# First attention: written-out engine programs, one part per group, and a chunk's output work split over units and groups

## The edit

The programs of TensorE, ScalarE and GpSimd in the first attention lose their hardware loops: all steps are written out. One part is made per step, in steps 1 to 18, where there were one, two or three in steps 1 to 11; ScalarE makes it after the step's second unit where it came after the whole step. What stood between the loops is put into the steps: the out projection of chunk c into steps 12, 20 and 28 (TensorE's turns before unit 0, ScalarE's copy after unit 1, the product before unit 2, VectorE's residual and statistics after unit 3), the reciprocal square root before GpSimd's next step, the norm in the next step's unit 1, and the gate scores two steps after the projection in the same four places. TensorE's wait for the gate weights moves from the end to step 4. A semaphore that nothing waits for is removed. What is computed stays the same.

```diff
@@ -264,12 +264,9 @@
         OUT_LAG = 4
-        OUT_AT = [(c + 1) * ITERS // CHUNKS + OUT_LAG for c in range(CHUNKS - 1)]
+        OUT_AT = {(c + 1) * ITERS // CHUNKS + OUT_LAG: c for c in range(CHUNKS - 1)}
         PIECES = [(b, a) for b in range(BATCH) for a in range(PARTS)]
-        PARTS_AT = {1 + n: PIECES[n + 2 * PARTS:n + 2 * PARTS + 1] for n in range(5)}
-        PARTS_AT.update({6 + n: PIECES[2 * n + 11:2 * n + 13] for n in range(5)})
-        PARTS_AT[11] = PIECES[21:]
-        FAR = OUT_AT[0]
+        PARTS_AT = {1 + n: piece for n, piece in enumerate(PIECES[2 * PARTS:])}
         SETUP = 9
@@ -477,24 +473,14 @@
 
-                for it in range(FAR):
+                for it in range(ITERS + LAG):
+                    if it - 1 in OUT_AT:
+                        rstd(1, OUT_AT[it - 1])
                     step(it // 2, it % 2)
                     if it < CHUNKS:
                         add_bias(0, it, bo_b[0])
-                    for b, a in PARTS_AT.get(it, ()):
-                        if a < PARTS - 1:
-                            leave(0, b, a)
-                for c in range(CHUNKS - 1):
-                    if c:
-                        with pool.Fori(OUT_AT[c - 1] // 2, OUT_AT[c] // 2) as h:
-                            step(h, 0)
-                            step(h, 1)
-                    rstd(1, c)
-                with pool.Fori(OUT_AT[-1] // 2, ITERS // 2) as h:
-                    step(h, 0)
-                    step(h, 1)
-                step(ITERS // 2, 0)
-                step(ITERS // 2, 1)
+                    if it in PARTS_AT and PARTS_AT[it][1] < PARTS - 1:
+                        leave(0, *PARTS_AT[it])
 
@@ -662,7 +648,7 @@
                 def step(h, p):
-                    k, v = back(h, p, 1), back(h, p, LAG + 1)
+                    it, k, v = 2 * h + p, back(h, p, 1), back(h, p, LAG + 1)
                     for j in range(JH):
@@ -677,26 +663,16 @@
                             save_pkT(0, *k)
-
-                for it in range(FAR):
-                    step(it // 2, it % 2)
-                    for b, a in PARTS_AT.get(it, ()):
-                        part(0, b, a)
-                for c in range(CHUNKS - 1):
-                    if c:
-                        with act.Fori(OUT_AT[c - 1] // 2, OUT_AT[c] // 2) as h:
-                            step(h, 0)
-                            step(h, 1)
-                    if c:
-                        save_rowsT("gates", c - 1)
-                        save_logits(c - 1)
-                    save_rowsT("out0", c)
-                with act.Fori(OUT_AT[-1] // 2, ITERS // 2) as h:
-                    step(h, 0)
-                    step(h, 1)
-                save_rowsT("gates", CHUNKS - 2)
-                save_logits(CHUNKS - 2)
-                for it in range(ITERS, ITERS + 4):
+                        if j == 1 and it in PARTS_AT:
+                            part(0, *PARTS_AT[it])
+                        if j == 1 and it in OUT_AT:
+                            save_rowsT("out0", OUT_AT[it])
+                        if j == 1 and it - 2 in OUT_AT:
+                            save_rowsT("gates", OUT_AT[it - 2])
+                        if j == 3 and it - 2 in OUT_AT:
+                            save_logits(OUT_AT[it - 2])
+
+                for it in range(ITERS + 4):
                     step(it // 2, it % 2)
@@ -867,7 +843,7 @@
 
-            def beside(use, c):
+            def turn_beside(use, c):
 
@@ -876,6 +852,9 @@
                 turn_rows(use, c)
+
+            def beside(use, c):
+                turn_beside(use, c)
                 product(use, c)
@@ -1029,8 +1008,16 @@
                 def step(h, p):
-                    s, k, v, t = back(h, p, LAG), back(h, p, 1), back(h, p, LAG + 1), back(h, p, LAG + 2)
+                    it, s, k, v, t = 2 * h + p, back(h, p, LAG), back(h, p, 1), back(h, p, LAG + 1), back(h, p, LAG + 2)
                     for j in range(JH):
+                        if j == 0 and it in OUT_AT:
+                            turn_beside("out0", OUT_AT[it])
+                        if j == 2 and it in OUT_AT:
+                            product("out0", OUT_AT[it])
+                        if j == 0 and it - 2 in OUT_AT:
+                            turn_beside("gates", OUT_AT[it - 2])
+                        if j == 2 and it - 2 in OUT_AT:
+                            product("gates", OUT_AT[it - 2])
                         if live(h):
@@ -1049,21 +1036,10 @@
 
-                for it in range(FAR):
+                for it in range(ITERS + 1):
+                    if it == OUT_LAG:
+                        pe.wait_ge(route_in, 16 * 4)
                     step(it // 2, it % 2)
-                for c in range(CHUNKS - 1):
-                    if c:
-                        with pe.Fori(OUT_AT[c - 1] // 2, OUT_AT[c] // 2) as h:
-                            step(h, 0)
-                            step(h, 1)
-                    if c:
-                        beside("gates", c - 1)
-                    beside("out0", c)
-                with pe.Fori(OUT_AT[-1] // 2, ITERS // 2) as h:
-                    step(h, 0)
-                    step(h, 1)
-                beside("gates", CHUNKS - 2)
-                step(ITERS // 2, 0)
                 pe.wait_ge(pkT_saved[0], ITERS)
@@ -1115,7 +1091,6 @@
             attention0()
-            pe.wait_ge(route_in, 16 * 4)
             beside("out0", CHUNKS - 1)
@@ -1389,13 +1364,15 @@
                 def step(h, p):
+                    it = 2 * h + p
                     for j in range(JH):
                         lists0(h, p, j)
+                        if j == 3 and it in OUT_AT:
+                            add_attention(0, OUT_AT[it])
+                        if j == 1 and it - 1 in OUT_AT:
+                            normalize(1, OUT_AT[it - 1])
 
                 for it in range(ITERS + 4):
-                    if it in OUT_AT:
-                        add_attention(0, OUT_AT.index(it))
-                        normalize(1, OUT_AT.index(it))
                     step(it // 2, it % 2)
```

More of the change, by code:

```diff
@@ L180, in build @@
         thr_step, thr_done = sem("thr_step"), sem("thr_done")
-        mask_go, masked = sem("mask_go"), sem("masked")
+        masked = sem("masked")
         max_done = sem("max_done")
@@ L429, in masks @@
                     pool.wait_ge(st_done[0], n - JH + 1)
-                pool.sem_inc(mask_go, 1)
                 for qt in range(KT):
```

## What the kernel has to compute

```python
x = x + _L0_attn_ref(_layernorm(x), ...)   # 16 heads of 8, top 27 scores of each row kept
x = x + _L0_ffn_ref(_layernorm(x), ...)    # top-1 of 16 experts, limited capacity
x = x + _L1_attn_ref(_layernorm(x), ...)   # 16 heads, rotary positions
x = x + _L1_ffn_ref(_layernorm(x), ...)    # 128 -> 512 -> 128, relu

# in _L0_attn_ref, after Q, K, V = proj(...):
scores = jnp.einsum('bhqd,bhkd->bhqk', Q, K) / math.sqrt(D)
thresh = jax.lax.top_k(scores, U)[0][..., -1:]
scores = jnp.where(scores < thresh, -jnp.inf, scores)
attn = jax.nn.softmax(scores, axis=-1)
context = jnp.einsum('bhqk,bhkd->bhqd', attn, V)
return context.transpose(0, 2, 1, 3).reshape(B, L, Dm) @ Wo.T + bo

# in _L0_ffn_ref, the first step:
logits = tokens @ gate_w.T
```

## Baseline

| | |
|---|---|
| measured | 997.86 us, median of 3 (994.87 to 1001.28) |
| profiled execution | 1001.56 us, span 999.7 us, mean granted TensorE clock 0.863 |
| TensorE (PE) matmul busy | 731.6 us, 73% |
| VectorE (DVE) busy | 707.5 us, 71% |
| ScalarE (ACT) busy | 580.4 us, 58% |
| GpSimd (POOL) busy | 425.7 us, 43% |

### Profiler output for the unedited kernel

One profiled execution on the slowest core, in us unless ns is written; L12 is line 12 of the kernel. 1 busy time (PEld: TensorE's weight loads), 2 busy tenths in 40 slices (PEclk: granted clock), 3 DMA queues, 4 the chain that ended last, 5 costly groups with the idle time before them and its releaser, 6 DMA issues.

```text
span 999.7 us, 18984 instructions
## 1 busy us (share of the span) xinstructions
PE 731.6 (73%) x4912; PEld 419.4 (42%) x4912; DVE 707.5 (71%) x2378; ACT 580.4 (58%) x1693; POOL 425.7 (43%) x703
## 2 busy tenths in 40 slices
PE   6567867776687786877777777309737789989978
PEld 3233434333343343433434443209613445545546
DVE  6688897885999996999997994303556645555462
ACT  6567777766687874877775774002214456655521
POOL 4146446434545463454633636154176433341130
PEclk9777897778889976999996997559968899999999
DMA  2250100010000010010010110026211222222001
GB/s 78 72 171 16 34 27 26 13 35 18 13 29 24 14 38 12 14 40 15 21 42 10 34 42 24 22 66 185 70 37 44 77 82 70 72 74 72 17 1 43
DMA packets 46937, 44.77 MB, mean 45 GB/s; under 512 B 4748, under 2 KB 34444, under 8 KB 46872
## 3 DMA queue, kind: packets, MB, share of 16 engines
q1 hardware_dynamic: 44568, 37.74, 12.3%
q0 software_dynamic: 2304, 6.29, 2.3%
HBM read 33.01 MB, written 11.01 MB: 44 GB/s over the span
## 4 chain that ended last, share of the span: by engine, by line
DVE 31%; PE 24%; issue 17%; DMA 9%; POOL 8%; SPq 6%; ACT 6%; POOLq 0%; ACTq 0%; DVEq 0%
DVE rest L1273 6%; DMA ring<-parts_d 6%; DVE top L1254 5%; DVE top L1268 5%; DVE top L1261 4%; DVE top L1279 4%; SPq L331 4%; ACT sign L651 3%; PE ps L1017 2%; POOL drop L433 2%; PE ps L950 2%; PE ps L1151 2%; DMA parts_d<-hT 2%; PE ps L955 2%; PE ps L951 2%
## 5 line engine op out<-in xcount | busy, mean ns | idle before, releaser
L651 ACT ACTIVATE sign<-s_sb,top 128x256 bf16<-128x256 f32 x512 | 253.5, 496 | 72.1 <-DVE top L1254 70.3
L433 POOL TENSOR_SCALAR drop<-s_sb,thr 128x256 bf16<-128x256 f32 x256 | 230.5, 921 | 124.5 <-DVE thr L1328 124.5
L950 PE MATMUL ps<-sign,far_b 128*128 128x512 bf16 x256 | 109.1, 426 | 88.4 <-DVE top L1279 60.6
L982 PE MATMUL ps<-pkT,sel 128*128 128x512 bf16 x256 | 105.6, 412 | 30.7 <-ACT pt_sb L632 17.0
L1254 DVE MAX8 top<-s_sb 128x8 f32<-128x256 f32 x256 | 95.0, 411 | 38.9 <-ACT s_sb L661 38.9
L1336 DVE TENSOR_REDUCE row_max<-ps 128x4 f32<-128x1024 f32 x64 | 78.3, 1224 | 56.1 <-PE ps L970 54.2
L955 PE MATMUL ps<-ring 128*128 (+1 forms) x512 | 108.8, 298 | 0.0
L951 PE MATMUL ps<-ones_b,low_b 128*128 128x512 bf16 x256 | 108.5, 424 | 0.0
L985 PE MATMUL ps<-ring 128*128 (+1 forms) x512 | 107.4, 293 | 0.0
L1273 DVE MATCH_REPLACE8 rest<-top,ps 128x256 f32<-128x256 f32 x256 | 103.9, 411 | 0.0
L1268 DVE MAX8 top<-ps 128x8 f32<-128x256 f32 x256 | 95.8, 414 | 5.1 <-PE ps L955 5.0
(11 more groups left out here) (156 smaller groups left out, 1275.3 us busy)
## 6 DMA issues: line engine op xcount, KB each, us to landing
ring<-parts_d SPq DMA_DIRECT2D x192, 48.0 KB
ring<-parts_d SPq DMA_DIRECT2D x64, 144.0 KB
parts_d<-hT SPq DMA_DIRECT2D x96, 64.0 KB, 2.6
ring<-in_w SPq DMA_DIRECT2D x16, 256.0 KB, 2.9
ring<-in_w POOLq DMA_DIRECT2D x16, 256.0 KB, 4.5
dispatched<-zero_rows SPq DMA_DIRECT2D x1, 1280.0 KB, 7.6
xg<-dispatched SPq DMA_DIRECT2D x4, 320.0 KB, 5.4
expert_out<-y_sb SPq DMA_DIRECT2D x16, 80.0 KB, 2.4
```

The lines of the kernel that those rows point to most:

```text
L433: ins = nc.gpsimd.tensor_scalar(drop[:, j, qt, :], s_sb[:, p, u, :], thr[:, p, u:u + 1], None, ALU.is_lt)
L651: ins = nc.scalar.activation(sign[:, r, j % 2, qt, :], s_sb[:, p, u, :], ACT.Sign, scale=-1.0, bias=top[:, p, u, 8 * r + 7:8 * r + 8], acc ...
L950: nc.tensor.matmul(out, far_b[:], sign[:, r, j % 2].rearrange("p q n -> p (q n)"), start=True, stop=False, skip_group_check=True)
```

## On the chip

Faster: a run takes 5.4% less time than it did.

The changed kernel takes 944.62 us (median of 4; 940.85 to 947.34) where the kernel before took 999.44 us (median of 4) beside it: a ratio of 0.9455, 95% interval 0.9403 to 0.9507. Its profiled execution took 947.34 us, its span 945.5 us.

A forecast was written before the change was run, and what follows sets the result against it. The prediction took VectorE to set the pace in the first attention, at 16.17 us between two choices of thresholds. Its terms summed as 997.9 - 23 - 23 - 2 + 4 = 954 us, range 942 to 970 us.

The forecast's parts named there:

- the two main terms: First attention: ten front passes at 2.3 us give 23 us, and the three chunk breaks give about 23 us.
- new short waits: Six TensorE insertions waiting for a row copy, and the 1.04 us reciprocal square root before three masks: 4 us lost in all.
- VectorE sets the pace, and a step of the front has room down to the pace of the later ones.: First attention: VectorE sets the pace; front passes take 18.5 us each, against 16.17 us between 255 and 390 us.
- The part copy comes late, and holds up the masks, which hold up the scores.: Front: GpSimd idles 7.82 us for ScalarE's part copy, delaying masks and scores; VectorE lacks scores 22.1 us in ten waits.
- Ten steps at 2.3 us are 23 us.: Front: copying the part in a pass's second unit saves 18.5 - 16.2 = 2.3 us in each of ten passes.
- The three breaks cost 33.6 us above a steady step, of which 23 go.: Chunk breaks of 28.2, 28.0 and 25.9 us: 33.6 us above three steady passes; VectorE's own 3.6 us each stay.
- About 2 us at the end: First step after the loop: the last gate scores no longer stand ahead of it, perhaps 2 us gained.
- The rival, that written-out programs cost 2.3 us per step by their code,: Code fetch slows the front, so 20 passes leaving loops each gain 2.3 us: 1022 us; slower by over 1% given 0.02.

## Afterwards

### Why the prediction was right

The prediction was 954 us in a range of 942 to 970; the kernel took 944.62 us. Direction, mechanism and the two main terms held; the gain was put at 44 us, and between the first and the last thresholds of the attention it was 54 us. Of the 10 us between them, the front gave 3.4 more than forecast, the breaks 1.1, and the other intervals 5.6, where the new short waits hardly came. (The front is the ten first intervals between two choices of thresholds by VectorE; the breaks are the three intervals with a chunk's residual and statistics.)

The main cause is two queues in which short work stood behind long waits. The larger is the place of ScalarE's copy of a bfloat16 part: with that copy alone put back behind the whole step the changed kernel takes 974.9 us, 30.3 us more than 944.6. The other is the output work of a chunk, done in one block while all engines drained: with it left in blocks, the loops written out and the part copy moved as in the change, the kernel takes 965.5 us, 20.9 us more. Writing the programs out brings nothing by itself: alone it takes 997.7 us, a ratio of 1.0014 (0.9985 to 1.0042) to the kernel before.

**VectorE sets the pace, and a step of the front has room down to the pace of the later ones.** Right. The front went from 18.5 to 15.85 us per step.

**The part copy comes late, and holds up the masks, which hold up the scores.** Right, and shown by the copy alone. Put back, it runs in one such step at 113.70 us, behind a copy that waited 2.33 us for TensorE; GpSimd's masks start at 115.52 though the thresholds were ready at 112.71; ScalarE's next copy of scores waits for the masks, and VectorE waits 1.98 us for that copy. In the changed kernel the masks start right with the thresholds. The Trainium skill, in "Perfetto Trace Analysis", section "Sequencer Loop", has an engine's sequencer read the next instruction and push it into a queue, and the instruction then wait for its semaphores. ScalarE's order in this trace agrees, with the part copy starting only after the copy that idled 2.33 us.

**Ten steps at 2.3 us are 23 us.** Mis-sized: they gave 26.4 us, 2.6 each. The pace they were compared with, 16.17 us, was the mean of a loop stretch in which VectorE waited 4.3 us for scores in seven waits. The undisturbed pace was in the same stretch as the interval of 15.78 us, and the front reached 15.85.

**The three breaks cost 33.6 us above a steady step, of which 23 go.** Right in mechanism and nearly in size: 84.3 us became 60.1 us, 24.1 less. VectorE's 7.7 us waits for the projection are gone. The third break was put at 25.9 us by taking ten steps at 16.17 us from a longer stretch; it is 28.0 us by the starts themselves. And of VectorE's own work 3.65 us were counted as what must stay; a changed break takes 20.05 us, 4.3 us above a steady 15.8. Against three steps of 15.8 us the breaks stood at 36.9 us and not 33.6, and 12.7 us stay and not 11: the slips of 3.3 and 1.8 us partly cancelled, which is some luck in so near a size.

**4 us of new short waits,** from TensorE's insertions that wait for a row copy and from the reciprocal square root ahead of the masks. This term failed most: they cost VectorE next to nothing. Between 234 and 256 us, with the first projection's residual, the square root and the gate scores' turns in it, all its waits make 1.2 us, the longest 0.5. VectorE has about 3.5 us of listing in a step's first unit for which it holds scores already, and the square root and the first two masks (1.04 + 1.84 us) nearly fit under it. Over the other eighteen intervals, in which the gate scores stand, the time even fell by 3.6 us, of which 1.6 us are the last interval's, below.

**About 2 us at the end**, from gate scores that no longer stand before the first step after the loop: the last interval between thresholds fell from 14.66 to 13.04 us, 1.6 us.

**The rival, that written-out programs cost 2.3 us per step by their code,** was rightly given little. With the loops written out and nothing else the front stays at 18.4 us per step and the later steps at 16.0 in the mean (287.8 us for eighteen), as before. The Trainium skill, in "Runtime: NRT & Kernel Launch", section "Instruction fetch mechanics", says that code is fetched ahead in sequence and that a taken branch can break this. The traces show no loss from the longer code (0.54 MB in the first instruction queue against 0.39), and the run shows no gain from the missing branches.

### What to carry to other kernels

Where an engine works through its program in order, ask of every short instruction on a side path what stands ahead of it, and what that one waits for: a copy of 0.6 us behind the wrong wait, made once in each of 18 steps, cost 30 us here, three hand-overs away from where the pacing engine's idle time showed. Work that stood between steps was better cut here at the points where one engine hands over to another and laid at different units of a step, and the consumer placed last, so that each hand-over ran under work that the pacing engine could already do. To size such a gain, compare with the shortest undisturbed step and not with the mean of a stretch that has waits of its own.

### What I had not expected

Written-out programs made no difference, although the loops ran over two steps each and intervals in them alternate between 15.78 and 16.07 us: alone they changed the time by a ratio of 1.0014 (0.9985 to 1.0042).

The granted TensorE clock rose with the change, from a mean of 0.863 to 0.900 over the profile, and from 0.81 to 0.94 over the first ten intervals, with TensorE's work unchanged. No run holds the clock apart from the waits, but the single intervals bound what it can be worth. In the kernel before, two of the ten first intervals had a granted clock of 0.91 and still took 18.1 and 18.3 us; so a late part copy costs more than 2 us at that clock too. Of the intervals without a break, the one at 0.80 in the changed kernel took 16.6 us, and those at 1.0 took 15.8 to 16.0. So a step at a low clock came out up to some 0.8 us longer, and a part of the front's 26.4 us may have come through it; how much stays open.
